# Another order of work in a batch of Taylor attention, on TensorE, ScalarE and DVE

## The chip, the cores and the metric

The kernel runs on one core of one Trainium2 chip. The metric is the time of one execution on the device in microseconds (us), lower is better.

## The reference

The input x is normalised token by token (8 batches of 512 tokens, 128 numbers each). To it are added the result of an attention whose softmax is replaced by a second-order Taylor expansion, and that of a block with four hard-routed trees (q, k, v and f) around a softmax attention. The change lies in the first of the two:

```python
normed = rms_norm(x, gamma)
q = (normed @ w_q).reshape(b, n, h, dh).transpose(0, 2, 1, 3)      # 8 heads of 16
kv = (normed @ w_kv).reshape(b, n, 2, h, dh).transpose(2, 0, 3, 1, 4)
k, v = (kv[0], kv[1])
q = second_taylor_expansion(q * dh ** (-0.5))    # 1, x, and the products x_i x_j
k = second_taylor_expansion(k)
kv_state = jnp.einsum('bhnd,bhne->bhde', k, v)
k_sum = jnp.sum(k, axis=2)
den = jnp.einsum('bhnd,bhd->bhn', q, k_sum)
out = jnp.einsum('bhnd,bhde->bhne', q, kv_state) * (1.0 / jnp.maximum(den, EPS))[..., None]
return out.transpose(0, 2, 1, 3).reshape(b, n, h * dh) @ w_out
```

## The kernel before, in words

Each engine has its own program, written out by hand, and takes its instructions in that order. An instruction that waits for a semaphore holds up all that stand behind it on its engine. Nothing is scheduled by a planner.

The kernel first normalises x and sorts the tokens by the group of leaves that the upper levels of the trees q, k and v send them to. Then seven of the eight batches of the Taylor attention run, while POOL scatters the tokens to their sorted places in DRAM and ScalarE's queue clears another DRAM buffer, a piece per batch. Then come the leaves of the trees q, k and v (tiles of 128 slots, three at a time), the softmax attention, the eighth Taylor batch (while POOL scatters tokens for the tree f), and the leaves of f.

A Taylor batch is a call of `taylor(i)` on each of three engines. They work on three batches at a time: `taylor(i)` holds the middle part of batch i, the keys and queries of batch i+1, and the end of batch i-1. What each function does:

- `sum_keys(i)` on TensorE: the state, 64 small products of values and key features, into PSUM bank 3. `keep_state(i)` on DVE takes it out (four products by the weights of the features, and a copy).
- `keys(i+1)` and `queries(i+1)` on TensorE: 8 products each, into banks 1 and 2, and bank 0. `keys_back` and `queries_back` on ScalarE scale them into the features and square them; `key_products` and `query_products` on DVE make the other quadratic features, 15 instructions each.
- `features_t(i, n)`, n from 0 to 9: four transposes of query features, alternately into banks 1 and 2. `features_back(i, n)` on ScalarE copies them out. From n = 2 on, a transpose waits for the copy made two before it, whose bank it takes; for n = 0 and 1 it waits for the keys of batch i+1 to be out of the bank.
- `state_t(i)`: 20 transposes of the state into bank 0 (plain products with the unit matrix), `state_back(i)` copies them.
- `sums(i, half, c)`: four products of state and transposed features each, four calls per batch; `add_constant(i, half)` on DVE adds the feature 1 and takes a half out into `attnT`.
- `sums_back(i)`: 8 transposes of `attnT` into banks 6 and 7; `over_weights(i)` on DVE divides by the sum of the weights.
- `attn_t(i)` (4 transposes) and `attn_back(i)` (copy on ScalarE), `project(i)` (8 matmul instructions with the output matrix), `add_to_x(i)` on DVE. Both write bank 3.

TensorE can run a product of the state only when ScalarE has copied it, `project` only behind `attn_back`. `sum_keys(i)` waits for `add_to_x(i-2)`, which frees its bank. The batches are: `taylor(0)`, five in a loop (1 to 5, on TensorE written out), and `taylor(6)`, which has no keys and queries to make and is followed by the end of batch 6. Batch 7 runs later, by itself, with `taylor(7, first=True, last=True)`. The semaphore `t_added` at 7 starts TensorE on the leaves and POOL on the weights of the second tree.

Of the kernel before, what the change touches and what calls it, by code (L numbers as in the profile page):

```python
# [69 lines left out]
def build(nc, x, w1, w2, bias, wroot, nbroot, turns, wqkv, gamma, wout, out):  # L70
# [164 lines left out]
    def bank(n, cols=512, banks=1):  # L235
        return psum[:, n * 512:n * 512 + (cols if banks == 1 else banks * 512)]
# [71 lines left out]
    def key_products(eng, engine, i):  # L308
        eng.wait_ge(s["t_kv_out"], i * 2 + 2)
        products(engine, kfeat.rearrange("p t h f -> p (t h) f"), s["t_kfeat"])  # L310

    def query_products(eng, engine, i):
        eng.wait_ge(s["t_q_out"], i + 1)
        products(engine, qfeat.rearrange("p t h f -> p (t h) f"), s["t_qfeat"])

    def products(engine, of, signal):

        at = 2 * DH
        for apart in range(1, DH):
            n = DH - apart  # L320
            last = engine.tensor_tensor(of[:, :, at:at + n], of[:, :, 0:n], of[:, :, apart:DH], ALU.mult)  # L321
            at += n
        last.then_inc(signal, 1)
# [7 lines left out]
    with nc.Block() as block:  # L331
# [203 lines left out]
        def _(dve):  # L535
# [156 lines left out]
            def keep_state(i):  # L692
                dve.wait_ge(s["t_state_acc"], i + 1)
                dve.wait_ge(s["t_stateT_tr"], i)
                dve.wait_ge(s["t_attnT"], i * 2)
                acc = bank(3)[:, 0:2 * FCOLS].rearrange("p (s f) -> p s f", s=2)
                for j in range(PACK):
                    rows_j = slice(j * VCOLS, (j + 1) * VCOLS)
                    V.tensor_tensor(state[rows_j, :, j * FEAT:(j + 1) * FEAT], acc[rows_j, :, 0:FEAT],
                                    feat_weight[rows_j, :].unsqueeze(1).broadcast_to([VCOLS, 2, FEAT]), ALU.mult)  # L700
                V.tensor_copy(state_one[:, :], acc[:, :, FEAT]).then_inc(s["t_state"], 1)

            def add_constant(i, half):
                dve.wait_ge(s["t_out"], i * 2 * SPANS + (half + 1) * SPANS)
                dve.wait_ge(s["t_back"], i)
                dve.wait_ge(s["t_state"], i + 1)
                V.tensor_scalar_add(attnT[:, half, :], bank(4 + half), state_one[:, half:half + 1]).then_inc(s["t_attnT"], 1)

            def over_weights(i):

                dve.wait_ge(s["t_back"], i + 1)
                dve.wait_ge(s["t_attn_tr"], i)
                back = bank(6, banks=2).rearrange("p (m e) -> p m e", e=VCOLS)
                step(V.tensor_scalar_max(den[:, :], back[:, :, DH], EPS))
                step(V.reciprocal(rden[:, :], den[:, :]))
                V.tensor_tensor(attn.rearrange("p t (h e) -> p (t h) e", e=DH), back[:, :, 0:DH],
                                rden[:, :].unsqueeze(2).broadcast_to([P, TPB * HEADS, DH]), ALU.mult).then_inc(s["t_attn"], 1)

            def add_to_x(i):
                dve.wait_ge(s["t_proj"], i + 1)  # L720
                mine = x_all[:, bass.ds(i * TPB, TPB), :]
                V.tensor_tensor(mine, mine, bank(3).rearrange("p (t d) -> p t d", d=D), ALU.add).then_inc(s["t_added"], 1)

            def taylor(i, first=False, last=False):
                keep_state(i)
                if not first:
                    over_weights(i - 1)
                if not last:
                    key_products(dve, V, i + 1)
                if not first:  # L730
                    add_to_x(i - 1)
                add_constant(i, 0)
                if not last:
                    query_products(dve, V, i + 1)
                add_constant(i, 1)
# [163 lines left out]
        def _(act):  # L899
# [30 lines left out]
            def rows_back(i):  # L930
                act.wait_ge(s["t_q_out"], i)
                A.copy(batch_scale[:, :], stat["attn_scale"][:, bass.ds(i * TPB, TPB)]).then_inc(s["t_scale"], 1)
# [28 lines left out]
            def features_back(i, n):  # L961

                act.wait_ge(s["t_qtr"], i * 2 * CHUNKS + n + 1)
                act.wait_ge(s["t_out"], i * 2 * SPANS)
                half, c = n // CHUNKS, n % CHUNKS
                A.copy(featT[half][c], bank(1 + n % 2)[0:min(P, HFEAT - c * P), :]).then_inc(s["t_featT"], 1)  # L966

            def state_back(i):
                act.wait_ge(s["t_stateT_tr"], i + 1)
                A.copy(stateT.rearrange("p s n e -> p (s n e)"), bank(0)).then_inc(s["t_stateT"], 1)  # L970

            def attn_back(i):
                act.wait_ge(s["t_attn_tr"], i + 1)
                act.wait_ge(s["t_proj"], i)
                A.copy(attn_T, bank(3)).then_inc(s["t_attn_T"], 1)

            def taylor(i, first=False, last=False):
                if not last:
                    rows_back(i + 1)
                    keys_back(i + 1)  # L980
                for n in range(2 * CHUNKS):
                    features_back(i, n)
                    if n == 2:
                        state_back(i)
                    if n == 5 and not first:
                        attn_back(i - 1)
                if not last:
                    queries_back(i + 1)
# [122 lines left out]
        def _(pe):  # L1111
# [85 lines left out]
            def queries(i):  # L1197
                for t in range(TPB):
                    last = T.matmul(bank(0)[:, t * D:(t + 1) * D], xT[i][:, t * P:(t + 1) * P], wqkv_sb[:, 0:D], start=True,
                                    stop=True)  # L1200
                last.then_inc(s["t_q"], 1)
# [44 lines left out]
            def sums(i, half, c):  # L1246

                pe.wait_ge(s["t_stateT"], i + 1)
                pe.wait_ge(s["t_featT"], i * 2 * CHUNKS + half * CHUNKS + PACK + c)
                for j in range(PACK):  # L1250
                    f = featT[half][j + c]
                    last = T.matmul(bank(4 + half)[VCOLS * j:VCOLS * (j + 1), :],  # L1252
                                    stateT[0:f.shape[0], half, 2 * j + c, :], f, start=c == 0,
                                    stop=c == SPANS - 1)
                last.then_inc(s["t_out"], 1)

            def sums_back(i):
                pe.wait_ge(s["t_attnT"], i * 2 + 2)
                for t in range(TPB):
                    for half in range(2):  # L1260
                        at = (2 * t + half) * P
                        last = T.transpose(bank(6, banks=2)[:, at:at + P], attnT[:, half, t * P:(t + 1) * P], eye[:, :])
                last.then_inc(s["t_back"], 1)

            def attn_t(i):
                pe.wait_ge(s["t_attn"], i + 1)
                for t in range(TPB):
                    last = T.transpose(bank(3)[:, t * P:(t + 1) * P], attn[:, t, :], eye[:, :])
                last.then_inc(s["t_attn_tr"], 1)

            def project(i):
                pe.wait_ge(s["t_attn_T"], i + 1)
                for t in range(TPB):
                    last = T.matmul(bank(3)[:, t * D:(t + 1) * D], attn_T[:, t * P:(t + 1) * P], wout_sb[:, :], start=True,
                                    stop=True)
                last.then_inc(s["t_proj"], 1)

            def taylor(i, first=False, last=False):

                if not (first and last):  # L1280
                    sum_keys(i, first)
                if not last:
                    keys(i + 1)
                if not first:
                    sums_back(i - 1)
                for n in range(2 * CHUNKS):
                    features_t(i, n, last)
                    if n == 2:
                        state_t(i)
                    if n == 5:  # L1290
                        if not first:
                            attn_t(i - 1)
                        sums(i, 0, 0)
                    if n == 6:
                        sums(i, 0, 1)
                    if n == 7 and not first:
                        project(i - 1)
                if not last:
                    queries(i + 1)
                sums(i, 1, 0)  # L1300
                sums(i, 1, 1)

# [267 lines left out]
```

## Time and profile before

| what | value |
|---|---|
| median of 3 runs | 713.26 us (707.91, 713.26, 714.11) |
| the profiled execution, device time | 711.46 us |
| its span, from the first to the last instruction | 709.8 us |
| mean granted TensorE clock | 0.900 |
| busy in the span: TensorE, weight loads, DVE, ScalarE, POOL | 78%, 63%, 57%, 37%, 52% |

All rows below come from that one execution, in us from its span's start. A share of busy time is a mean over stages of very different kinds, so the rows are of single stages. A clock of 1.00 is TensorE at its full 2.4 GHz, 0.50 is 1.2 GHz.

### The profile page before, as it was taken

How to read it: one execution, taken by the hardware profiler on the slowest of the kernel's cores; microseconds unless marked ns; L12 is line 12 of the kernel's file. 1: busy time of each engine (PE TensorE's matmuls, PEld its weight loads, DVE VectorE, ACT ScalarE, POOL GpSimd, SP SyncE). 2: the span in 40 equal slices, each digit the busy share in tenths (PEclk: the TensorE clock that was granted, in tenths of full speed). 3: DMA queues.
4: the chain of work that ended last, by engine and by line, in shares of the span. 5: the costliest groups of instructions: out<-in, count | busy, mean ns of one | idle time of the engine just before them, and what ended most of it. 6: DMA issues, size and time to landing. Idle time of an engine off the chain costs nothing.

```text
span 709.8 us, 15671 instructions
## 1 busy us (share of the span) xinstructions
PE 554.5 (78%) x4382; PEld 444.2 (63%) x4383; DVE 407.3 (57%) x1254; ACT 261.4 (37%) x657; POOL 370.9 (52%) x449
## 2 busy tenths in 40 slices
PE   0736688998887789997999998999978681888860
PEld 0421566676665689986898886686856351677650
DVE  5817967777852456654666663567675710466550
ACT  0340355556532244443444443645434030322210
POOL 7157877777702500067744001777472676177773
PEclk9975799999997899999999998999997575799985
DMA  7996155334531954479666452222100822654500
GB/s 241 379 349 222 35 127 123 105 103 102 128 145 31 283 166 129 135 198 325 176 167 164 124 153 66 82 83 72 43 15 1 322 105 90 160 139 132 140 18 0
DMA packets 98884, 99.02 MB, mean 140 GB/s; under 512 B 10101, under 2 KB 83346, under 8 KB 98048
## 3 DMA queue, kind: packets, MB, share of 16 engines
q1 hardware_dynamic: 51696, 46.96, 21.5%
q0 software_dynamic: 13648, 30.32, 13.9%
q10 hardware_dynamic: 33504, 21.27, 11.3%
q8 instruction: 21, 0.34, 0.2%
q14 instruction: 15, 0.12, 0.1%
HBM read 49.85 MB, written 48.58 MB: 139 GB/s over the span
## 4 chain that ended last, share of the span: by engine, by line
PE 55%; DVE 14%; issue 10%; DMA 7%; POOL 7%; ACT 4%; DVEq 1%; POOLq 1%; SPq 0%; ACTq 0%
PE psum L1350 10%; PE psum L1383 9%; DMA rows<-slots 5%; DVE arena L321 4%; PE psum L1332 4%; PE psum L1243 4%; POOL slots_f L517 4%; PE psum L1365 3%; PE psum L1432 3%; PE psum L1349 3%; PE psum L1252 2%; PE psum L1382 2%; POOL out L524 2%; PE psum L1226 2%; PE psum L1438 2%
## 5 line engine op out<-in xcount | busy, mean ns | idle before, releaser
L457 POOL DMA_INDIRECT slots<-token_rows,dest x96 | 105.4, 1098 | 30.5 <-issue 29.0
L1350 PE MATMUL psum<-arena,leaf_place 128*128 x504 | 117.9, 319 | 0.0
L1383 PE MATMUL psum<-arena,leaf_place 128*128 x504 | 114.7, 311 | 0.0
L461 POOL DMA_INDIRECT sort_then_gather<-sorted_out,dest x64 | 61.2, 957 | 80.7 <-DMA sorted_out<-leaf_place 53.6
L1332 PE MATMUL psum<-eye,rows 128*128 128x128 f32 x252 | 70.3, 286 | 28.8 <-DMA rows<-slots_f 18.0
L1350 PEld LDWEIGHTS psum<-arena,leaf_place 128*128 128x128 f32 x504 | 79.9, 200 | 5.1
L524 POOL DMA_INDIRECT out<-leaf_place,arena x63 | 61.6, 979 | 37.7 <-DVE leaf_place L781 19.3
L1383 PEld LDWEIGHTS psum<-arena,leaf_place 128*128 128x128 f32 x504 | 78.3, 196 | 4.4
L321 DVE TENSOR_TENSOR arena<-arena 128x480 f32<-128x480 f32 (+14 forms) x210 | 72.4, 423 | 11.8 <-ACT arena L955 10.9
L1020 ACT ACTIVATE leaf_place<-psum 128x384 f32<-128x384 f32 x84 | 41.3, 492 | 80.1 <-PE psum L1365 78.1
L1382 PE MATMUL psum<-arena,leafT 72*128 x252 | 56.7, 225 | 17.6 <-issue 14.9
L761 DVE TENSOR_SCALAR low<-psum 128x21 bf16<-128x21 f32 x84 | 15.6, 186 | 95.0 <-PE psum L1350 94.9
L1365 PE MATMUL psum<-eye,leaf_place 128*128 128x128 f32 x252 | 69.7, 280 | 0.0
L1349 PE MATMUL psum<-arena,hot 96*128 96x136 bf16 x252 | 58.1, 230 | 7.7 <-issue 6.1
L291 POOL DMA_DIRECT2D arena<-bias_parts x27 | 13.9, 523 | 93.4 <-DMA sorted_out<-leaf_place 62.3
L1332 PEld LDWEIGHTS psum<-eye,rows 128*128 128x128 f32 x252 | 36.7, 147 | 31.2 <-issue 17.3
L1243 PE MATMUL psum<-eye,arena 128*128 128x128 f32 (+1 forms) x320 | 49.5, 294 | 7.0 <-ACT arena L966 2.3
L1243 PEld LDWEIGHTS psum<-eye,arena 128*128 128x128 f32 (+1 forms) x320 | 37.6, 147 | 25.6 <-ACT arena L966 18.2
L790 DVE TENSOR_TENSOR leafT<-psum,own_tile 72x384 bf16<-72x384 bf16 x84 | 46.4, 552 | 8.4 <-PE psum L1365 5.0
L770 DVE TENSOR_TENSOR leaf_place<-psum,leaf 128x384 f32<-128x384 f32 x84 | 46.8, 557 | 2.9
L966 ACT COPY arena<-psum 128x512 f32<-128x512 f32 (+1 forms) x64 | 36.0, 588 | 25.2 <-PE psum L1243 25.2
L1013 ACT COPY hot<-group_hot 96x3 bf16 (+1 forms) x63 | 12.4, 197 | 78.6 <-PE psum L1332 77.3
(208 smaller groups left out, 1185.1 us busy)
## 6 DMA issues: line engine op xcount, KB each, us to landing
slots<-arena SPq DMA_DIRECT2D x3, 4032.0 KB, 25.6
rows<-slots SPq DMA_DIRECT2D x63, 192.0 KB
sorted_out<-leaf_place ACTq DMA_DIRECT2D x63, 192.0 KB
slots_f<-unused_row ACTq DMA_DIRECT2D x6, 1349.2 KB
arena<-in_w SPq DMA_DIRECT2D x2, 2176.0 KB, 22.7
arena<-in_w POOLq DMA_DIRECT2D x16, 272.0 KB, 7.2
arena<-in_w SPq DMA_DIRECT2D x2, 2048.0 KB, 10.6
arena<-in_w POOLq DMA_DIRECT2D x16, 256.0 KB, 7.4
```

What stands on the lines that cost most here:

```text
L321: last = engine.tensor_tensor(of[:, :, at:at + n], of[:, :, 0:n], of[:, :, apart:DH], ALU.mult)
L457: pool.indirect_dma_start(slots[r], bass.IndirectOffsetOnAxis(ap=dest[:, t, r:r + 1], axis=0), xn_all[:, t, :], None).then_inc(scattered[r ...
L461: pool.indirect_dma_start(to, None, sorted_out[r], bass.IndirectOffsetOnAxis(ap=at[:, tile, r % QKV:r % QKV + 1], axis=0)).then_inc(done, 16)
L524: pool.indirect_dma_start(out, bass.IndirectOffsetOnAxis(ap=base_rows[:, n * TRIO + t, D:D + 1].bitcast(I32), axis=0), res[b][:, t, :], No ...
L770: V.tensor_tensor(hid[b], h[:, :, 0:HID].rearrange("p t (j l) -> p t j l", l=LW), leaf[:, :, :].unsqueeze(3).broadcast_to([P, TRIO, LPG, L ...
L1243: last = T.transpose(bank(1 + n % 2)[0:chunk.stop - chunk.start, t * P:(t + 1) * P], mine, eye[:, :])
L1332: last = T.transpose(bank(b)[:, t * P:(t + 1) * P], rows[b][:, t, :], eye[:, :])
L1349: T.matmul(to, hot[b][:, t:t + 1].broadcast_to([PARTS * GROUPS, P]), b1_v, start=True, stop=False)
L1350: last = T.matmul(to, rowsT[b][:, t * P:(t + 1) * P], w1_v[:, bass.ds(g * COLS, COLS)], start=False, stop=True)
L1365: last = T.transpose(bank(4)[:, t * P:(t + 1) * P], hid[b][:, t, :, :].rearrange("p j l -> p (j l)"), eye[:, :])
L1382: T.matmul(to, leafT[b][:, t, :], b2_v[:, bass.ds(g * D, D)], start=True, stop=False)
L1383: last = T.matmul(to, hidT[b][:, t * P:(t + 1) * P], w2_v[:, bass.ds(g * D, D)], start=False, stop=True)
```

## The change

Three engines take the parts of a batch in another order; each instruction and each wait stays with its part. On TensorE `sums_back(i-1)` goes behind the first group of feature transposes, `state_t(i)` behind the fourth instead of the third, `attn_t(i-1)` from behind the sixth group to behind the eighth, and `project(i-1)` from behind the eighth group to behind `queries(i+1)`. On ScalarE the copies `state_back` and `attn_back` move along with `state_t` and `attn_t`. On DVE `add_constant(i, 0)` goes ahead of `add_to_x(i-1)`. The first batch has no end of an earlier one, so only the move of `state_t` touches it; this is so too for batch 7.

```diff
@@ DVE, taylor
                 if not last:
                     key_products(dve, V, i + 1)
+                add_constant(i, 0)
                 if not first:
                     add_to_x(i - 1)
-                add_constant(i, 0)
                 if not last:
                     query_products(dve, V, i + 1)
                 add_constant(i, 1)
@@ ScalarE, taylor
                 for n in range(2 * CHUNKS):
                     features_back(i, n)
-                    if n == 2:
+                    if n == 3:
                         state_back(i)
-                    if n == 5 and not first:
+                    if n == 7 and not first:
                         attn_back(i - 1)
@@ TensorE, taylor
                 if not last:
                     keys(i + 1)
-                if not first:
-                    sums_back(i - 1)
                 for n in range(2 * CHUNKS):
                     features_t(i, n, last)
-                    if n == 2:
+                    if n == 0 and not first:
+                        sums_back(i - 1)
+                    if n == 3:
                         state_t(i)
                     if n == 5:
-                        if not first:
-                            attn_t(i - 1)
                         sums(i, 0, 0)
                     if n == 6:
                         sums(i, 0, 1)
                     if n == 7 and not first:
-                        project(i - 1)
+                        attn_t(i - 1)
                 if not last:
                     queries(i + 1)
+                if not first:
+                    project(i - 1)
                 sums(i, 1, 0)
                 sums(i, 1, 1)
```

## Rows read from the trace of the kernel before

**Rows 1.** Busy time by stretch: window, length, five engines, clock, DMA share, GB/s.

```profile
161.91:182.22 20.31, 18.36 (x192) 13.74 (x192) 15.50 (x42) 11.41 (x28) 15.43 (x17) 1.00 0.46 115
...
203.50:225.50 22.00, 17.79 (x129) 12.85 (x127) 6.27 (x14) 7.18 (x13) 0.00 (x0) 0.89 0.00 1
```

**Rows 2.** Waits, four batches (121.40 to 202.58): total us, times, longest.

```profile
DVE token_rows L722 <- PE psum L1274: 12.4, 4, 3.1
```

**Rows 3.** The chain of waits through one batch: start, us, what.

```profile
163.57 0.60 ACT feat L966
...
164.87 2.06 PE psum L1226 x20
...
167.46 0.57 ACT arena L966
...
174.11 0.91 PE psum L1199 x8
...
175.12 1.16 ACT arena L955 x4
...
181.52 0.67 DVE leaf_place L707
```

**Rows 4.** Timeline of TensorE, the same batch: start, us, instructions, idle before.

```profile
161.93 1.10 PE L1262 MATMUL psum<-eye,leaf_place 128*128 128x128 f32 x8 [1.33 <-DVE leaf_place L707]
162.86 1.04 PE L1243 MATMUL psum<-eye,arena 128*128 128x128 f32 x8
164.21 0.66 PE L1243 MATMUL psum<-eye,arena 128*128 128x128 f32 x4 [0.32 <-ACT feat L966]
...
168.08 0.66 PE L1243 MATMUL psum<-eye,arena 128*128 128x128 f32 x4 [0.26 <-ACT arena L966]
...
172.18 1.06 PE L1274 MATMUL psum<-wout_sb,leaf_place 128*128 128x128 f32 x8
...
174.93 1.93 PE L1252 MATMUL psum<-arena 128*32 128x512 f32 x16
...
178.87 1.99 PE L1193 MATMUL psum<-wqkv_sb,arena 128*128 128x256 f32 x8
```

**Rows 5.** Timeline of DVE, the same batch.

```profile
161.91 1.92 DVE L699 TENSOR_TENSOR arena<-psum,arena 32x304 f32<-32x304 f32 x4
...
173.41 0.69 DVE L722 TENSOR_TENSOR token_rows<-token_rows,psum 128x512 f32 x1 [3.12 <-PE psum L1274]
...
176.30 5.22 DVE L321 TENSOR_TENSOR arena<-arena 128x480 f32<-128x480 f32 x15 [1.54 <-ACT arena L955]
```

**Rows 6.** Timeline of ScalarE, the same batch.

```profile
180.03 0.37 ACT L943 ACTIVATE arena<-psum,batch_scale 128x128 f32<-128x128 f32 x1 [2.34 <-PE psum L1193]
...
180.80 0.38 ACT L945 ACTIVATE arena<-psum,batch_scale 128x128 f32<-128x128 f32 x1
...
182.25 0.66 ACT L949 ACTIVATE arena<-arena 128x512 f32<-128x512 f32 x1
```

**Rows 7.** Half microseconds at the last batch; columns as in rows 1.

```profile
202.50:203.00 0.50, 0.49 (x3) 0.50 (x4) 0.42 (x1) 0.00 (x0) 0.00 (x0) 0.51 1.15 345
...
205.50:206.00 0.50, 0.50 (x4) 0.28 (x2) 0.39 (x1) 0.45 (x1) 0.00 (x0) 0.58 0.00 0
```

**Rows 8.** Timeline of TensorE into and through the last batch.

```profile
195.24 1.93 PE L1252 MATMUL psum<-arena 128*32 128x512 f32 x16
...
202.51 1.97 PE L1262 MATMUL psum<-eye,leaf_place 128*128 128x128 f32 x8 [3.26 <-DVE leaf_place L707]
...
209.88 0.66 PE L1243 MATMUL psum<-eye,arena 128*128 128x128 f32 x4 [0.26 <-ACT arena L966]
```

**Rows 9.** Timelines of POOL and DVE at the two attention results.

```profile
225.82 4.68 POOL L291 DMA_DIRECT2D arena<-bias_parts  x9 [30.57 <-DVE token_rows L722]
...
588.17 0.69 DVE L722 TENSOR_TENSOR token_rows<-token_rows,psum 128x512 f32<-128x512 f32 x1 [3.72 <-PE psum L1274]
...
595.11 0.96 POOL L517 DMA_INDIRECT slots_f<-token_rows,dest_f  x1 [0.30 <-issue]
```

## The prediction, before the result was known

> **What bounds the kernel now.** I read first the table by stage, then the waits of four of the seven attention batches that run ahead of the leaf trees, then the chain of work through one of them, then that batch engine by engine. Write batch i for one call of `taylor(i)`, f0 to f9 for `features_t(i, 0..9)` on TensorE, c0 to c9 for their copies `features_back` on ScalarE. The reader is to see in [rows 1] that a batch takes 20.31 us (the edges of that window are two successive starts of `keep_state`), that TensorE is busy for 18.36 of it, DVE for 15.50, ScalarE for 11.41, and that the TensorE clock is full. So no engine is full; the batch is a ring through three engines. [rows 2] names the longest wait of one engine in it: DVE stands 3.1 us per batch at `add_to_x` until `project` is through, but that wait lies off the ring, because DVE needs the queries next and they come later still. [rows 3] is the ring: the sums' transposes, features, 2.06 us of `state_t`, c3 behind its copy, then TensorE without a break to the eight query products (0.91), ScalarE's copy of the queries (1.16), fifteen `query_products` on DVE, the constant (0.67), and again the sums' transposes. TensorE does `sums`, `sum_keys` and `keys` beside the last three and then stands 1.33 us [rows 4].
>
> **The scale.** Let Q be the end of the queries, taken as the start of the next matmul: 174.93 [rows 4]. Counted from the Q before it (20.3 earlier, 154.6), the old batch has: the query products' end on DVE at +6.6, sums' transposes at +7.3 (161.93), f2 at +9.6 (164.21), `state_t` at +10.2 (164.87), f5 at +13.4 (168.08), `project` at +17.5 (172.18), next Q at +20.3.
>
> **The change part by part.** No instruction is added or removed, and none of those moved issues a DMA; SP's and POOL's queues are passed by none of them. What moves is the order on three engines, and I walk it once round.
>
> 1. *`project(i-1)` goes behind the queries.* It is eight products of the queries' shape, 0.91 [rows 3]. The queries, and all that hangs on them, come 0.91 earlier; what stands behind on TensorE (`sums`, `sum_keys`, `keys`) comes 0.91 later after Q. So from Q: `project` +0, `sums` +0.9, `keys` 3.94 later (174.93 to 178.87, [rows 4]) at +4.85. ScalarE took the first keys 1.16 after their start (180.03), had two tiles 1.15 later (180.80 + 0.38) and all four at its square, 2.22 later (182.25), which took 0.66 [rows 6]: +6.0, +7.15, +8.2, and c0 is free to go at +8.9. `sum_keys` wants `add_to_x(i-1)`, which part 2 has done before the `sums` are.
>
> 2. *`add_to_x` then stands between the queries and their products on DVE.* It begins 1.23 after `project` starts (172.18 to 173.41) and lasts 0.69 [rows 4, 5]: the products start at +1.9, where ScalarE alone would have let them at +1.4 (176.30). They last 5.22: end +7.1, against +6.6. This new wait takes 0.5 of what part 1 gives. Queued behind it on DVE are those products and the second constant; waiting for them are f0 and the sums' transposes. `add_constant(i, 0)`, moved ahead of `add_to_x`, costs nothing: its sums stand ahead of f7, f8, f9 and the queries on TensorE, and DVE idles there 3.1 us; without that cover it would cost its 0.67 [rows 3].
>
> 3. *f0 goes ahead of `sums_back(i-1)`.* It no longer waits for the constant, only for the query products (+7.1) and the first two tiles of keys out of its bank (+7.15): f0 at +7.2. Eight transposes take 0.93 (161.93 to 162.86, [rows 4]), so its four some 0.45. The constant ends at +7.75, the eight sums' transposes follow at +7.8, f1 at +8.7. c0 at +8.9 releases f2 0.64 later (163.57 to 164.21, [rows 3, 4]) at +9.55. c1 follows c0 by some 0.5, so f3 at +10.05. The gain of f0's place is thus taken by ScalarE, which is late with the keys by part 1: f2 comes where it came before.
>
> 4. *`state_t` goes behind f3.* It starts at +10.5 (before +10.2); the four products of `keep_state` take 1.92 from +7.8 [rows 5] and are not late. It ends at +12.55. But f3 is now done and copied in its shadow, so after it only f4 and f5 remain ahead of `sums(i, 0, 0)`, and the wait of f5 for c3, which stood behind the state's copy on ScalarE (0.57, [rows 3]), is gone: f5 at +13.0 instead of +13.4.
>
> 5. *`attn_t` behind f7, its copy behind c7.* The same instructions lie on TensorE between f5 and Q, only in another order; I cost it at nothing. What covers it: the copy would be done near +17.8, and `project` wants it at the next Q, near +18.9; without the cover, `project` and part 2 start later by what is missing.
>
> So from f5 on the path holds all that it held but `project`: the next Q at 20.3 - 0.4 - 0.9 = +19.0, a gain of 1.3. Small waits on that path may go with it: the upper bound is all of TensorE's idle time, 20.31 - 18.36 = 1.95. The lower is 0.5, what rival A leaves. I take **1.4 for each of the five full batches, 7.0**, near the sum, since most of the idle 1.95 (1.33 of it) stands ahead of the sums' transposes and is replaced by shorter waits, not removed. Batch 0 has no `project`, `attn_t` or `sums_back`: it gains the 0.4 of part 4, and since no `project` stands behind its queries the next batch opens about 0.4 earlier: 0.8.
>
> The last batch ahead of the trees has no keys. Before, TensorE stood 3.26 us ahead of it and then ran at half speed: the granted clock was 0.51 in the half microsecond after 202.50 and came back near 205.9 [rows 7, 8]. Now TensorE ends `sum_keys` at +4.85, where the keys would begin, and f0 starts at +7.1: 2.2 us idle. No row has such a gap. The nearest below, 1.33 [rows 4], kept the clock at 1.00; the nearest above, 3.26, lost it. 2.2 is, just, nearer to the first: f5 comes at +13.0 where it was at 209.88, Q + 14.6 with this Q at 195.24 [rows 8], 1.6; and `project` runs while c9 is made, which is worth up to a copy's 0.57 more: I take 2.0. If the clock falls, the first 3.4 us again do the work of 1.7; less some 0.4 that would have been spent in waits for c0 and c1, 0.7 is left.
>
> The batch that runs late in the kernel hides all that happens to it: its result arrives at 588.86, and POOL, one scatter each 0.96 + 0.30 us, comes to the first scatter that wants it at 595.11 [rows 9].
>
> **Sum:** 0.8 + 7.0 + 2.0 = 9.8 us (8.5 with the clock lost). The first leaf tree begins that much earlier, and I expect it all to be kept: the DMA engines are idle from 203.5 on [rows 1], so rows, weights and scatters for the tree were there 22 us before, and the next tree's weights are issued by POOL when the attention result is in, after 30.57 us of waiting for just that [rows 9]; they shift with it. The profiled execution took 711.46; 711.46 - 9.8 = 701.7. The median of the three runs lies 1.8 above that execution, which would give 703.5. Forecast 702.5.
>
> **A rule that would speak against it.** The new batch opens with f0, eight transposes, f1, f2, f3: 24 transposes in a row. In the trace the clock rose from 0.50 to 1.00 near 205.9 when TensorE had run nothing but transposes since 202.51 [rows 7, 8]. The Trainium skill, page "TensorE: Matmul & The Clock Gate", section "Part 4: PE-mode transpose", holds that transposes don't count as TensorE being busy, so that the full clock doesn't come with them. The trace disagrees. What it would do here is rival D.
>
> **Rivals.**
> - A, *the moved product comes back as a wait* (0.13): ScalarE's keys and c0 are 0.9 later after Q, and if f2 and f3 wait for them longer than I worked out, by the whole 0.91, a full batch gains 0.5 and the sum is 5 x 0.5 + 2.8 = 5.3: 707. For it: c0 and the DVE ring arrive within 0.2 us of one another. Against: each term is a distance taken from the old trace.
> - B, *the tree starts when it did* (0.09), by a transfer that I overlooked: 711.5 to 713. Against it are the empty DMA engines.
> - C, *`project` late, slower* (0.04): DVE stands in order at `add_to_x`, so each 0.1 by which `project` starts after Q goes into the ring; from 1.4 us on the batch is slower than before. That takes the attention's copy 2.5 us later than worked out; at Q + 2.0 five batches lose 0.6 each, with the last one's gain gone: 715. Against: ScalarE is busy 11.4 of 20.3 us.
> - D, *the clock falls in each opening* (0.03, slower): eight sums' transposes took 1.97 at half speed against 1.10 at full [rows 4, 8], so 24 lose some 2.6, five times 13, less the 9.8: 715. Against it is the rise at 205.9.
>
> **How the numbers follow.** The forecast's case (0.71) is a gain of 7.5 to 12.5, that is 1.2 to 1.7 per batch and either clock in the last: 699 to 705; runs of before lie up to 5.4 apart from their median, so its low end is 696. To hold 8 in 10 the range reaches rival A with some spread: 696 to 709. About 1% (7.1 us) is what a measurement of this kernel tells from no change. Faster by more: the forecast's case less its upper edge, 0.69. Within: that edge, A and B, 0.25. Slower: C, D and a remainder, 0.06.
>
> **What would show it.** In the changed trace the batch should be 18.7 to 19.0 us long, TensorE idle about 1 us of it; DVE should go from `add_to_x` to the query products without a gap; f2 should wait for c0, not the sums' transposes for the constant by more than 0.1; the half clock at the last batch should be gone or not (2.0 or 0.7); the late batch should change nothing. Wrong would be: a wait of `project` for the attention's copy, a clock below 1.00 in a full batch, or a later start of the tree than the last batch's end allows.

## The result, and the profile after

The changed kernel takes 703.73 us (median of 5 runs, 702.95 to 708.03) beside 713.26 for the kernel before; the ratio is 0.9891 (95% interval 0.9844 to 0.9937). A second series gave 703.31 beside 711.85, ratio 0.9882 (0.9845 to 0.9918). The ratios are those of the means, which fell by 7.8 and 7.9 us, where the medians fell by 9.5 and 8.5. The forecast was 702.5, in a range of 696 to 709.

The profiled execution of after took 708.03 (span 706.3), the longest of its five, so its end is not the median's end. What it shows well are the batches. First the busy times by stretch, as [rows 1], between two successive starts of `keep_state`'s last copy:

```profile
156.06:174.86 18.80, 18.18 (x193) 13.71 (x193) 15.45 (x41) 11.06 (x28) 14.54 (x15) 1.00 0.54 120
```

A batch takes 18.80 us where it took 20.31 [rows 1], and TensorE is busy in it for 18.18: of the 1.95 that it stood idle 0.62 is left. Next TensorE's timeline through that batch, to be read beside [rows 4]; what stands in brackets is the idle time ahead and who ended it:

```profile
165.22 1.06 PE L1274 MATMUL psum<-wout_sb,leaf_place 128*128 128x128 f32 x8
166.21 1.93 PE L1252 MATMUL psum<-arena 128*32 128x512 f32 x16
...
170.15 1.99 PE L1193 MATMUL psum<-wqkv_sb,arena 128*128 128x256 f32 x8
172.60 0.63 PE L1243 MATMUL psum<-eye,arena 128*128 128x128 f32 x4 [0.46 <-ACT arena L945]
173.06 1.04 PE L1262 MATMUL psum<-eye,leaf_place 128*128 128x128 f32 x8
173.94 0.60 PE L1243 MATMUL psum<-eye,arena 128*128 128x128 f32 x4
174.70 1.17 PE L1243 MATMUL psum<-eye,arena 128*128 128x128 f32 x8 [0.16 <-ACT feat L966]
175.71 2.21 PE L1226 MATMUL psum<-eye,arena 128*128 128x32 f32 x20
177.75 1.06 PE L1243 MATMUL psum<-eye,arena 128*96 128x128 f32 x8
...
184.02 1.06 PE L1274 MATMUL psum<-wout_sb,leaf_place 128*128 128x128 f32 x8
```

Counted from `project` at 165.22, which is where the queries end (Q): f0 starts at +7.4, the sums' transposes at +7.8, f1 at +8.7, f2 at +9.5, `state_t` at +10.5, f4 at +12.5 and the next `project` at +18.8. The wait for the constant (1.33 in [rows 4]) and the wait of f5 for c3 are gone; two short ones for ScalarE are left. DVE, to be read beside [rows 5]:

```profile
166.46 0.69 DVE L722 TENSOR_TENSOR token_rows<-token_rows,psum 128x512 f32 x1 [3.04 <-PE psum L1274]
167.06 5.17 DVE L321 TENSOR_TENSOR arena<-arena 128x480 f32<-128x480 f32 x15
172.15 0.75 DVE L707 TENSOR_SCALAR leaf_place<-psum,state_one 128x512 f32<-128x512 f32 x1
```

The same 3 us of waiting for `project` stand there as before, but now the query products follow without a gap: the wait has moved onto the ring of work that sets the length of a batch.

The last batch ahead of the trees, in half microseconds as [rows 7], and its first group of transposes, as [rows 8]:

```profile
192.00:192.50 0.50, 0.50 (x7) 0.50 (x6) 0.49 (x2) 0.36 (x1) 0.00 (x0) 0.90 1.13 352
192.50:193.00 0.50, 0.50 (x5) 0.50 (x4) 0.49 (x2) 0.00 (x0) 0.00 (x0) 0.50 1.20 391
...
195.50:196.00 0.50, 0.50 (x6) 0.50 (x4) 0.00 (x0) 0.20 (x1) 0.00 (x0) 0.69 0.14 33
```

```profile
191.08 0.66 PE L1243 MATMUL psum<-eye,arena 128*128 128x128 f32 x4 [2.07 <-DVE arena L321]
```

TensorE stood 2.07 us, began at full clock, and lost it 1.3 us later for 3.4 us. The full account, from `sum_keys` of batch 0 to the first leaf transposes (read from the timelines of DVE and TensorE; "state" is the start of `keep_state`'s last copy, of batch 1 or 6; the first column is a time from the span's start, the others are lengths):

| | sum_keys(0) | to state(1) | state(1) to state(6) | state(6) to leaves | in all | leaves to the end |
|---|---|---|---|---|---|---|
| before | 75.14 | 27.92 | 101.46 | 21.07 | 150.45 | 484.2 |
| before, second profile | 73.25 | 27.70 | 101.37 | 21.18 | 150.25 | 486.9 |
| after | 72.59 | 27.14 | 94.02 | 20.39 | 141.55 | 492.2 |
| after, second profile | 72.87 | 27.09 | 94.03 | 20.39 | 141.51 | 485.4 |

By the first profiles the batches give 8.9 us: 0.8 in the first, 7.4 in the five full ones, 0.7 in the last. By the second ones they give 8.7. Whether the rest keeps them is the first question below.

### The profile page after: what moved, and what is told of

The parts are those of the page before. It is cut to its first block, busy times and chain, and to the rows that moved or that the text cites. A ratio compares the mean times of both kernels' runs of the same rounds, so it can differ in the third digit from the quotient of the medians.

```text
span 706.3 us, 15671 instructions
## 1 busy us (share of the span) xinstructions
PE 554.8 (79%) x4382; PEld 447.0 (63%) x4383; DVE 407.6 (58%) x1254; ACT 259.0 (37%) x657; POOL 370.5 (52%) x449
## 4 chain that ended last, share of the span: by engine, by line
PE 58%; DVE 10%; issue 9%; DMA 9%; POOL 7%; ACT 3%; DVEq 1%; POOLq 1%; SPq 0%; ACTq 0%
PE psum L1350 10%; PE psum L1383 9%; DMA rows<-slots 5%; PE psum L1243 4%; PE psum L1332 4%; POOL slots_f L517 4%; PE psum L1365 3%; PE psum L1252 3%; PE psum L1349 3%; PE psum L1432 2%; PE psum L1382 2%; PE psum L1226 2%; DVE arena L321 2%; PE psum L1448 2%; PE psum L1214 2%
## 5 line engine op out<-in xcount | busy, mean ns | idle before, releaser
L1350 PE MATMUL psum<-arena,leaf_place 128*128 x504 | 120.9, 326 | 0.0
L1383 PE MATMUL psum<-arena,leaf_place 128*128 x504 | 115.9, 314 | 0.0
L1332 PE MATMUL psum<-eye,rows 128*128 128x128 f32 x252 | 71.8, 292 | 32.6 <-DMA rows<-slots_f 22.1
L1350 PEld LDWEIGHTS psum<-arena,leaf_place 128*128 128x128 f32 x504 | 82.2, 205 | 5.4
L1383 PEld LDWEIGHTS psum<-arena,leaf_place 128*128 128x128 f32 x504 | 79.5, 199 | 4.5
L966 ACT COPY arena<-psum 128x512 f32<-128x512 f32 (+1 forms) x64 | 35.6, 591 | 18.5 <-PE psum L1243 18.5
## 6 DMA issues: line engine op xcount, KB each, us to landing
arena<-in_w SPq DMA_DIRECT2D x2, 2048.0 KB, 12.5
```

What stands on the lines that cost most here:

```text
L1332: last = T.transpose(bank(b)[:, t * P:(t + 1) * P], rows[b][:, t, :], eye[:, :])
L1350: last = T.matmul(to, rowsT[b][:, t * P:(t + 1) * P], w1_v[:, bass.ds(g * COLS, COLS)], start=False, stop=True)
L1383: last = T.matmul(to, hidT[b][:, t * P:(t + 1) * P], w2_v[:, bass.ds(g * D, D)], start=False, stop=True)
```

## The experiments

All ratios are to the kernel before, run beside. What one move is worth is read from the length of a full batch in the profile, since the intervals of most whole times overlap.

**1 and 2. Is the gain kept behind?** The changed kernel and the kernel before, unchanged, for a second profile each.

> The changed kernel once more, for a second profile. In its first profile a full batch took 18.8 us, and the stretch from the first sum_keys to the first leaf transposes fell from 150.5 to 141.5 us, but the stretch from there to the end grew from 484.2 to 492.2, with 4.9 us of it between the first and the last score product of the softmax attention. Theory: the batches' gain is kept, and the growth behind is chance in when gathered rows land; then the batch is again 18.8, the first stretch again 141 to 142, the later stretch anywhere between 483 and 492, the ratio 0.985 to 0.991. Rival (the gain is given back behind): the later stretch is again 490 or more and the softmax part again 101 us, and the ratio stays nearer 0.99 than the 9 us (0.987) would give.

> The kernel before once more, unchanged, for a second profile. In its first one the batches began at 75.1 us and the stretch from the first leaf transposes to the end was 484.2; in ten profiles of the other versions they began at 72.0 to 73.9 and that stretch was 485.4 to 492.2. Theory (both are chance of one execution, the batches' gain is kept whole): the start near 73 and the later stretch between 484 and 492 here too, the batches 20.3 each and 150.5 from sum_keys to the leaves. Rival (the shorter batches make the rest longer by 3 us): the later stretch again 484 or less.

Measured: the table's second and fourth row. The stretch from the leaves to the end was 485.4 in the changed kernel's second profile (its softmax part 96.5 us, not 100.8) and 486.9 in the other's; over all thirteen profiles of this study it lies between 484.2 and 492.2 with no clear order by version. The first profile of before happened to have the shortest stretch and the latest start. So the 8 us by which one pair of profiles differs behind the leaves is mostly chance: the changed kernel alone shows 485.4 and 492.2. The gain is kept as far as the ratios tell: 8.9 of 711.5 would be a ratio of 0.9875, which lies in both measured intervals (0.9891 and 0.9882 in their middle). That about 1 us is given back is not excluded.

**3. `project` alone.**

```diff
-                if not first:
-                    add_to_x(i - 1)
                 add_constant(i, 0)
+                if not first:
+                    add_to_x(i - 1)
...
-                    if n == 7 and not first:
-                        project(i - 1)
                 if not last:
                     queries(i + 1)
+                if not first:
+                    project(i - 1)
```

> From the kernel before, only project moved behind the queries, and add_constant(i, 0) ahead of add_to_x on DVE; the sums' transposes, state_t and attn_t stay where they were. Theory: the queries come 0.91 earlier, but DVE starts their products 0.5 later after them and ScalarE has the keys 0.9 later, so f0 to f2 and state_t come 0.4 later: 0.4 to 0.5 per batch, a batch of 19.8 to 19.9, and 2 to 3 us in all (ratio 0.996). Rival 1 (the move of project is the whole gain, f0 and state_t change nothing): a batch of 19.0 or less, 6 us or more. Rival 2 (the wait at add_to_x eats it all): 20.3 us, ratio 1.000.

Measured: ratio 1.0016 (0.9988 to 1.0044), a batch of 20.17 to 20.19. That is nearest to rival 2, a gain of 0.1 per batch; my 0.4 to 0.5 was wrong. Two rows of its TensorE show where the 0.91 went:

```profile
150.51 0.64 PE L1243 MATMUL psum<-eye,arena 128*96 128x128 f32 x4 [0.24 <-ACT arena L966]
...
159.61 1.09 PE L1262 MATMUL psum<-eye,leaf_place 128*128 128x128 f32 x8 [0.81 <-DVE leaf_place L707]
```

The sums' transposes come 7.73 behind the end of the queries (151.88) instead of 7.3: 0.43 for the wait at `add_to_x`, as worked out. And f9 (150.51) now waits for c7. `project` had stood between f7 and f8 and had given ScalarE the time to copy f7; without it f7, f8 and f9 run into that copy, which costs some 0.35 (from f5 to the end of the queries it is 6.31 instead of 6.85, 0.54 less and not 0.91). Together that is 0.8 of 0.91.

**4. `sums_back` and `state_t` alone.**

```diff
-                if not first:
-                    sums_back(i - 1)
                 for n in range(2 * CHUNKS):
                     features_t(i, n, last)
-                    if n == 2:
+                    if n == 0 and not first:
+                        sums_back(i - 1)
+                    if n == 3:
                         state_t(i)
...
-                    if n == 2:
+                    if n == 3:
                         state_back(i)
```

> From the kernel before, only the sums' transposes behind f0 and state_t with its copy behind f3; project and attn_t stay, DVE stays. Theory: without project in front of the keys, f0 goes at +6.7 after Q, the sums' transposes at +7.3, f1 +8.2, c0 is free at +8.0, f3 at +9.5, state_t at +10.0, f5 at +12.5 where it was +13.4: 0.9 per batch, 19.4 us, 5 to 6 us in all, more than project alone. Rival (ScalarE takes away f0's gain, as I worked it out for the whole change, whatever stands ahead): only the 0.4 of f3 beside state_t, 19.9 us, 2.5 us in all.

Measured: ratio 0.9909 (0.9875 to 0.9942), a batch of 19.25 (one of 19.33): 1.0 per batch, the theory's 0.9 and not the rival's 0.4. The sums' transposes no longer hold f0 up, and where TensorE waited 1.33 for the constant it now waits half as long, for the query products:

```profile
154.49 0.66 PE L1243 MATMUL psum<-eye,arena 128*128 128x128 f32 x4 [0.67 <-DVE arena L321]
```

This part carries the change. `project` alone (0.1) and this (1.0) make 1.1, not the 1.5 of both: 0.4 is in neither. In this run's profile the last batch kept its clock, so that it comes to the leaves 141.98 us after `sum_keys(0)`, as early as the changed kernel within 0.5 us; the whole times don't tell the two apart.

**5. `attn_t` put back.** From the changed kernel.

```diff
                     if n == 5:
+                        if not first:
+                            attn_t(i - 1)
                         sums(i, 0, 0)
...
-                    if n == 7 and not first:
-                        attn_t(i - 1)
...
-                    if n == 7 and not first:
+                    if n == 5 and not first:
                         attn_back(i - 1)
```

> From the changed kernel, attn_t and its copy alone put back behind f5 and c5, where they were; project stays behind the queries. Theory, from the run with project moved alone (from f5 to the end of the queries 0.55 less, not 0.91, with f9 waiting 0.24 for c7): what stands between f7 and f9 hides the copy of f7; without attn_t there f7, f8 and f9 come in a row and f9 waits: 0.35 per batch, 19.15 instead of 18.80, 1.8 us in all. Rival (as I costed it, the place of attn_t is worth nothing): 18.8.

Measured: batches of 19.23, 0.43 longer than the change; ratio 0.9876 (0.984 to 0.9912), no different from the change's within the intervals. In this profile, too, the last batch kept its clock. The wait is where the theory put it:

```profile
163.35 1.09 PE L1243 MATMUL psum<-eye,arena 128*128 128x128 f32 x8
164.68 0.64 PE L1243 MATMUL psum<-eye,arena 128*96 128x128 f32 x4 [0.24 <-ACT arena L966]
```

f7 and f8 in a row, then f9 1.33 behind f7's start where two groups take 0.9. And 19.23 is the batch of experiment 4 (19.25), which left `project` where it was: as long as `attn_t` stays in its old place, moving `project` gives nothing.

**6 and 7. The other two moves put back, one each.**

```diff
+                if not first:
+                    sums_back(i - 1)
                 for n in range(2 * CHUNKS):
                     features_t(i, n, last)
-                    if n == 0 and not first:
-                        sums_back(i - 1)
```

> From the changed kernel, the sums' transposes alone put back ahead of f0. Theory: f0 then waits for the constant, not for the query products: f0 at +8.7 instead of +7.2, c0 +9.3 instead of +8.9, f2 +9.95, f3 and state_t 0.4 later: 19.2. Rival (c1 sets f3, and f1 stands behind the sums' transposes either way, so f0's place is worth nothing): 18.8 to 18.9.

```diff
-                    if n == 3:
+                    if n == 2:
                         state_t(i)
...
-                    if n == 3:
+                    if n == 2:
                         state_back(i)
```

> From the changed kernel, state_t and its copy alone put back behind f2 and c2. Theory: it then starts at +10.0 instead of +10.5, but f3 and f4 come behind it and c3 stands behind the state's copy, so f5 comes at +13.4 instead of +13.0: 19.2. Rival (an earlier state is worth what f3 costs): 18.8.

Measured: batches of 19.30 (ratio 0.9918, 0.9882 to 0.9953) and 19.22 (0.9907, 0.9878 to 0.9937). Each move is worth 0.4 to 0.5 in the whole change; both theories hold, neither rival. `project` and `add_constant` were not put back alone: the first is priced with `attn_t`, by experiments 4 and 5, and what `add_constant` would cost in its old place (its 0.67 in the prediction) is argued from the order on DVE, not measured. In experiment 6 the sums' transposes wait for the constant again:

```profile
174.33 1.09 PE L1262 MATMUL psum<-eye,leaf_place 128*128 128x128 f32 x8 [0.80 <-DVE leaf_place L707]
```

In experiment 7, f5 waits for c3 again, as in [rows 4]:

```profile
162.42 0.66 PE L1243 MATMUL psum<-eye,arena 128*128 128x128 f32 x4 [0.26 <-ACT arena L966]
```

**8. A faster version?** From the changed kernel.

```diff
                 if not last:
                     keys(i + 1)
+                if not first:
+                    sums(i - 1, 1, 1)
                 for n in range(2 * CHUNKS):
                     features_t(i, n, last)
-                    if n == 0 and not first:
+                    if n == 1 and not first:
                         sums_back(i - 1)
...
                 sums(i, 1, 0)
-                sums(i, 1, 1)
+                if last:
+                    sums(i, 1, 1)
```

> From the changed kernel, the fourth product group of a batch, sums(i, 1, 1), moved behind sum_keys and keys of the next taylor, and the sums' transposes behind f1 instead of f0. Theory (what bounds the changed batch is c1, late because f1 stands behind the sums' transposes, and the keys, late behind the sums): the keys come 0.87 earlier, f0 at +7.2, f1 +7.6, the sums' transposes +8.1, f2 +9.0, f3 +9.5, state_t +9.9 (then held by keep_state) instead of +10.5: 18.2 us per batch, 0.6 less than the change, 3 us in all below it. Rival (TensorE is all but full, its own work plus the latency of a wait is the bound): 18.7 to 18.8, no difference to the change.

Measured: 699.75, ratio 0.9848 (0.9809 to 0.9887), an interval that overlaps the change's. The batch is 18.70, so the rival holds for it: TensorE has one wait of 0.17 left in it (for `keep_state`) and is full. The theory's 18.2 could not be had from 18.5 us of work:

```profile
156.01:174.71 18.70, 18.52 (x193) 13.56 (x192) 15.46 (x41) 11.01 (x28) 14.44 (x15) 1.00 0.51 116
```

Nevertheless 137.77 us passed from `sum_keys(0)` to the leaves, 3.7 less than with the change, 3.0 of it behind state(6): 17.40 instead of 20.39. There the clock stayed at 1.00 up to the leaves, and at the end `attn_t` took 0.66 and `project` 1.16 where the change took 1.12 and 2.07:

```profile
207.21 0.66 PE L1268 MATMUL psum<-eye,leaf_place 128*128 128x128 f32 x4 [1.40 <-DVE leaf_place L716]
208.54 1.16 PE L1274 MATMUL psum<-wout_sb,leaf_place 128*128 128x128 f32 x8 [0.67 <-ACT leaf_place L975]
```

The changed kernel's clock falls twice on this stretch: during the sums' transposes at 192.4, as shown above, and once more at 209.5, where its last `attn_t` begins. How much of the 3.0 is the clock's, this run doesn't show; the next two ask for that.

**9 and 10. What the lost clock costs.** From the changed kernel, products that nobody reads, in the gap of the last batch, eight calls in the first run and four in the second:

```diff
                 if not last:
                     keys(i + 1)
+                elif not first:
+                    for m in range(8):
+                        T.matmul(bank(1 + m % 2)[:, 0:2 * D], xT[EARLY][:, 0:P], wqkv_sb[:, D:3 * D], start=True, stop=True)
```

> From the changed kernel, eight products nobody reads (256 columns each, of the shape of the keys) put between sum_keys and f0 of the last batch ahead of the trees, in the 2.07 us in which TensorE stands there. Theory (that gap is what takes the clock to 0.50 some 0.9 us later, and that costs the last batch 1.3 us): the clock stays at 1.00 through the batch, f0 comes when it did, and from sum_keys of batch 0 to the first leaf transposes it is 139.9 to 140.3 us instead of 141.5. Rival 1 (the gap doesn't decide: with project moved not at all, a gap of 2.59 kept the clock): the clock falls there again, 141.5. Rival 2 (the filler holds f0 up): 142 or more. In the whole time 1.4 us is 0.002, near what five rounds tell.

> The filler again, four products instead of eight. Eight kept the clock at 1.00 but took 3.72 us, and f0 came 1.3 us later for it (192.57, 3.55 behind the filler's start, where 2.07 were free), so both effects were in one number. Four take 1.86, less than the 2.07. Theory: the clock stays at 1.00, f0 is not held up, and from sum_keys of batch 0 to the first leaf transposes it is 139.9 to 140.3 us instead of 141.5. Rival: 141.4 again, so that the clock is worth nothing here.

Measured with eight: the clock stayed at 1.00, but they ran for 3.7 us, and f0 came at 192.57, so that rival 2 was in the number too: 141.40 us, ratio 0.9868 (0.9829 to 0.9907). I had miscounted: the eight records of `keys` in the profile, counted as eight products ahead of the prediction too, are four calls; each of these products stands there as two records (eight calls of filler left sixteen, four left eight). With four:

```profile
189.65 1.99 PE L1286 MATMUL psum<-wqkv_sb,xT_late 128*128 128x256 f32 x8
191.78 0.65 PE L1243 MATMUL psum<-eye,arena 128*128 128x128 f32 x4
```

f0 is not held up: it starts 4.33 us behind the start of `sum_keys`, as in the changed kernel. It is 139.98 us, the theory's 140, but the theory left out the second fall. The clock is 1.00 only up to 210.3; there it falls, as the last `project` begins:

```profile
208.95 0.66 PE L1268 MATMUL psum<-eye,leaf_place 128*128 128x128 f32 x4 [1.40 <-DVE leaf_place L716]
210.28 2.07 PE L1274 MATMUL psum<-wout_sb,leaf_place 128*128 128x128 f32 x8 [0.68 <-ACT leaf_place L975]
```

Cut at the last `attn_t`, the stretch behind state(6) shows the two falls apart:

| | state(6) to last `attn_t` | last `attn_t` to leaves | clock |
|---|---|---|---|
| before | 16.99 | 4.08 | falls twice |
| after | 15.75 | 4.64 | falls twice |
| experiment 10 | 14.50 | 4.18 | falls at the last `project` only |
| experiment 8 | 14.13 | 3.27 | stays at 1.00 |

Experiment 10 is 1.7 us shorter than the change behind state(6) (18.68 for 20.39). Of this the first fall makes 1.25 (15.75 less 14.50); the other 0.46 is the last `attn_t`, which ran ahead of the second fall. Of the 3.0 of experiment 8 the first fall makes 1.25, the second 1.37 (4.64 less 3.27), and the new order itself 0.4. The whole time, 701.99 (ratio 0.9867, 0.9825 to 0.9909), doesn't tell 1.7 us apart.

**11. Both.** The version of experiment 8 with such products in three gaps of the last batch (three, two and one).

> The faster version (sums(i, 1, 1) behind the next keys, the sums' transposes behind f1) with products nobody reads in the gaps of the last batch: three ahead of f0, two behind the sums' transposes of batch 6, one behind its attn_t. Theory: the clock stays at 1.00 to the first leaf, so attn_t takes 0.66 and project 1.06 where the change took 1.12 and 2.07, and the first leaf transposes come 1.4 us earlier than the 137.8 us after sum_keys that the faster version took: 136.4; of the leaves' first products, which ran at half speed, another 1 to 2 us until rows from DRAM set the pace: 697 to 699 in all. Rival (the time behind is set by the rows and by gathered values, not by TensorE): 136.4 to the leaves, but the whole time as without the filler, 699.75.

Measured: 698.30, ratio 0.9815 (0.9776 to 0.9854), the lowest median of all. But it is 137.93 us to the leaves, not 136.4, and behind state(6) the same 17.40: the clock had already held in the profile of experiment 8, so there was nothing for the products to win over it. The intervals of 8 and 11 overlap, and whether the products gain anything in the median stays open.

## Why the prediction was right, and where a step was not

The time fell by 9.5 us at the median; the sum was 9.8 against the profiled execution. What carried it was right: the five full batches gave 7.4 us, and the two waits that the prediction named, for the constant and for c3, are gone from them. That the total came so near is in part luck. The batches gave 8.9, from 0.4 more than forecast in the full ones and 1.3 less in the last, and the median of the first series fell by more than the mean (7.8). Step by step:

1. *`project` behind the queries.* The distances behind Q held: `keys` +4.9, first keys on ScalarE +6.1 (worked out +6.0), f0 +7.4 (+7.2). But that part by itself is worth 0.1, not the 0.4 that parts 1 and 2 leave of 0.91: in its old place it had covered the copy c7, and this was overlooked.
2. *`add_to_x` ahead of the query products.* Held: +1.84 (+1.9), 0.43 measured for 0.5.
3. *f0 first.* f1 at +8.7 and f2 at +9.5 as worked out. "The gain of f0's place is taken by ScalarE" was right as a statement against the old batch and misleading as a price: put back, f0's place costs 0.5 (experiment 6).
4. *`state_t` behind f3.* Held: +10.5 and f5 at +13.0; put back it costs 0.43 (0.4).
5. *`attn_t` "costed at nothing".* This step failed. Put back it costs 0.43 (experiment 5): in its new place it covers c7, as `project` had done. The sum came out since the error stood on both sides: `project`'s 0.91 was counted whole behind f5, and it is whole only because `attn_t` fills its place.
6. *Five full batches at 1.4.* Measured 101.46 to 94.02, 1.49 each; the step's size was off by 0.4 us in 7.0. TensorE's idle time was to be about 1 us and is 0.62. *First batch 0.8*: 0.78 by the first profiles and 0.61 by the second. The stretch scatters by nearly as much: experiment 3 changes nothing ahead of state(1), and takes 27.42 where before took 27.92 and 27.70.
7. *The last batch at 2.0, with the clock kept.* This step failed: the clock fell. The other end, 0.7, is what was measured (21.07 to 20.39), but by another way than worked out: up to the last `attn_t` the gain is 1.24 (16.99 to 15.75), and 0.56 of it is lost behind, where the second fall came as `attn_t` began and not as `project` did. The price put on the lost clock, 1.3 (2.0 less 0.7), was right: 1.25. With the first fall kept away by filler the gain is 2.4 (21.07 to 18.68). The reason given for the kept clock, that 2.2 lies nearer to 1.33 than to 3.26, had two rows of the old trace against it: behind gaps no longer than 1.40 the clock fell there too, to 0.50 from 223.0 on, so that the last `project` took 1.97 instead of 1.06 [rows 4]:

```profile
221.51 0.66 PE L1268 MATMUL psum<-eye,leaf_place 128*128 128x128 f32 x4 [1.40 <-DVE leaf_place L716]
222.84 1.97 PE L1274 MATMUL psum<-wout_sb,leaf_place 128*128 128x128 f32 x8 [0.68 <-ACT leaf_place L975]
```

8. *The late batch changes nothing.* Its result is in at 580.4; POOL comes to the first scatter that wants it at 590.49. Held.
9. *All is kept behind.* Held within what the ratios tell, to about 1 us; a single pair of profiles would have denied it.

Of the rivals, A came near in one point: ScalarE does set f0 and f2 now (0.46 and 0.16 of waiting per batch), but not by 0.91. C and D are out: `project` starts right behind the queries, and the clock is 1.00 in the full batches, in which 24 transposes run in a row from 172.60 to 175.71. The Trainium skill, "TensorE: Matmul & The Clock Gate", section "Part 4: PE-mode transpose", has it that transposes don't count as busy in the same way, so that the full clock doesn't come with them. The trace disagrees, as it did in [rows 7]: in the second profile of before the clock rose to 1.00 at 203.5, when TensorE had run nothing but transposes since 200.31.

## What to carry to other kernels

In a ring through several engines, ask of each step that is moved what wait of another step it covered where it stood: taking `project` from between two transposes cost almost all that it gave until another step was put in its place. Price moves by putting each back in the whole change, as well as by making each alone; here 0.1 + 1.0 alone, and 0.4 to 0.5 for each of the three that were put back. With 0.2 us of TensorE's idle time left in a batch of 18.70, a further order has next to nothing to win there; what is left are the ends of the loop, where engines stand and the clock falls.

## What the runs showed of the hardware that I had not expected

The length of a gap alone doesn't tell whether TensorE's clock falls behind it. Ahead of the last batch a gap of 2.07 us was followed by 0.50 in two profiles (the change, twice) and by 1.00 in two others (experiments 5 and 7); one of 2.59 (experiment 4) kept the clock, one of 2.73 (experiments 3 and 6) lost it. Where it fell after 2.07, it did so 1.3 us after work had begun again. Shorter gaps close together can do it too: ahead of the leaves TensorE stands some 0.87, 1.40 and 0.68 us within 6 us, and the clock falls there in eleven of the thirteen profiles; in experiment 8 the same three gaps kept 1.00, and in experiment 11 filler stands in two of them. So the price of such a gap goes with a chance: here 1.25 us, or nothing.
